# Retrieval stage of an eight-layer network: order of next key sums, transposes, pair choice and copy

**Profile.** One profiled execution on the slowest core, in us unless ns is written; L12 is line 12 of the kernel. 1 busy time (PEld: TensorE's weight loads), 2 busy tenths in 40 slices (PEclk: granted clock), 3 DMA queues, 4 the chain that ended last, 5 costly groups with the idle time before them and its releaser, 6 DMA issues. The chain is left out here.

```text
span 1994.9 us, 24443 instructions
## 1 busy us (share of the span) xinstructions
PE 1727.8 (87%) x8667; PEld 1305.8 (65%) x8667; DVE 1222.1 (61%) x2617; ACT 940.8 (47%) x1599; POOL 647.5 (32%) x493
## 2 busy tenths in 40 slices
PE   6996998999988887787788689939999399999998
PEld 3654645666654466666667266628888189999998
DVE  3556466777652477677776455674555776666666
ACT  2541235545453577677777222222221256655554
POOL 3630000000001244433344221015552066666664
PEclk7996999999998988888899889959999589999999
DMA  3003010000001000000000500000000311111000
GB/s 121 1 1 142 0 50 0 1 1 1 1 0 64 0 0 1 1 1 1 1 0 1 201 1 1 0 0 1 1 1 1 107 54 48 46 46 48 17 1 22
DMA packets 16183, 49.22 MB, mean 25 GB/s; under 512 B 3640, under 2 KB 4544, under 8 KB 14016
## 3 DMA queue, kind: packets, MB, share of 16 engines
q1 hardware_dynamic: 16064, 47.68, 6.8%
HBM read 46.62 MB, written 1.05 MB: 24 GB/s over the span
## 5 line engine op out<-in xcount | busy, mean ns | idle before, releaser
L2239 DVE SCALAR_TENSOR_TENSOR x_sb<-bank,SC_late_sb,x_sb 128x256 f32<-128x256 f32 x512 | 206.3, 477 | 128.7 <-PE bank L2170 128.7
L2275 POOL TENSOR_TENSOR l_a_lo_sb<-SC_late_sb,l_a_hi_sb 128x512 fp32r<-128x512 f32 x136 | 177.4, 1306 | 64.1 <-ACT SC_late_sb L2260 64.1
L1413 POOL MEMSET ctx_sb<- 90x2048 f32 x1 | 1.8, 1802 | 495.8 <-POOLq L820 495.8
L1427 POOL TENSOR_TENSOR WB_sb<-l_keyexp_sb 128x1035 f32<-128x1035 f32 x32 | 61.5, 1944 | 290.9 <-DVE WA_sb L1371 115.0
L2170 PE MATMUL bank<-l_w_hi_sb,l_a_hi_sb 128*128 128x256 f32 x544 | 153.7, 282 | 1.1 <-DVE x_sb L2234 1.1
L2170 PE MATMUL bank<-l_w_hi_sb,l_a_lo_sb 128*128 128x256 f32 x544 | 153.9, 283 | 0.0
L2170 PE MATMUL bank<-l_w_lo_sb,l_a_hi_sb 128*128 128x256 f32 x544 | 153.9, 283 | 0.0
L2255 ACT ACTIVATE SC_late_sb<-bank 128x512 f32<-128x512 f32 x136 | 80.2, 590 | 143.2 <-PE bank L2156 143.2
L1251 PE MATMUL bank<-grid_sb,simT_hi_sb 90*128 90x512 f32 x192 | 75.5, 479 | 62.4 <-issue 57.5
L2266 POOL TENSOR_TENSOR l_w_lo_sb<-WA_late_sb,l_w_hi_sb 128x512 fp32r<-128x512 f32 x68 | 88.4, 1301 | 116.9 <-DVE l_w_hi_sb L2192 116.9
L2156 PE MATMUL bank<-l_xT_hi_sb,l_w_hi_sb 128*128 128x512 f32 x272 | 107.5, 395 | 0.0
(11 more groups left out here) (415 smaller groups left out, 4655.3 us busy)
## 6 DMA issues: line engine op xcount, KB each, us to landing
WA_late_sb<-experts SPq DMA_DIRECT2D x68, 256.0 KB, 2.6
WB_sb<-l_gu SPq DMA_DIRECT2D x1, 5632.0 KB, 19.0
WB_sb<-l_dn SPq DMA_DIRECT2D x1, 3072.0 KB, 25.8
ctx_sb<-ctx SPq DMA_DIRECT2D x2, 1024.0 KB, 5.2
WB_sb<-l_w SPq DMA_DIRECT2D x2, 1024.0 KB
WA_sb<-l_wq SPq DMA_DIRECT2D x1, 2048.0 KB, 9.9
WA_sb<-l_wo SPq DMA_DIRECT2D x1, 2048.0 KB, 17.4
WB_sb<-l_up_e SPq DMA_DIRECT2D x1, 2048.0 KB, 9.8
```

What stands on the lines that cost most here:

```text
L1427: nc.gpsimd.tensor_tensor(pw[h - 6].rearrange("p (a b) -> p a b", b=K_NK), keyexp[t % 2][:, h - 6, r0:r0 + ROWS].unsqueeze(2).to_broadcast ...
L2239: last = nc.vector.scalar_tensor_tensor(k.x[:, t, :], src[:, m * D:(m + 1) * D], route[:, t, i - R_SHC:i - R_SHC + 1], k.x[:, t, :], ALU.m ...
L2275: nc.gpsimd.tensor_tensor(aT[1][:, i % R_AHEAD, ts], sq[:, g % 4, :], aT[0][:, i % R_AHEAD, ts].bitcast(F32), ALU.subtract).then_inc(a_lo_ ...
```

**Timings so far.**

| what | value |
|---|---|
| median of 3 runs | 1997.04 us (1994.45 to 1997.24) |
| profiled execution: its time, its span | 1997.01 us, 1994.9 us |
| busy over the whole span: PE, DVE, ACT, POOL | 87%, 61%, 47%, 32% |
| 880 to 940 us (inside the stage), busy of 60 us: PE, DVE, ACT, POOL | 45.89, 44.80, 43.99, 21.62 us |
| the same stretch, granted TensorE clock | 0.90 |
| first and last key sums of the stage | 682.4 and 1085.3 us |

**Computes.**

```python
h = act(jnp.einsum('btd,cd->btc', hidden_states, W_up) + b_up)
h = jnp.einsum('btc,pc->btp', h, W_down) + b_down
q = jnp.einsum('btp,rp->btr', h, W_q)
q = q.reshape(b, t, 2, N_HEADS, D_RETR // 2).transpose(2, 0, 1, 3, 4)
sim = jnp.einsum('pbthn,hkpn->pbthk', q, keys)
scores, idx = lax.top_k(sim, K_PER_HEAD)
sx, sy = (scores[0], scores[1])
...
all_scores = (sx[..., :, None] + sy[..., None, :]).reshape(b, t, N_HEADS, K_PER_HEAD * K_PER_HEAD)
...
sc, pk = lax.top_k(all_scores, K_PER_HEAD)
indices = jnp.take_along_axis(all_indices, pk, axis=-1)
de = down_embed[indices]
ue = up_embed[indices]
z = jnp.einsum('btd,bthkd->bthk', h, de)
z = act(z * jax.nn.softmax(sc, axis=-1))
out = jnp.einsum('bthk,bthkd->btd', z, ue)
```

**Modification.** In TensorE's program the z products of the next pass stay behind two heads of transposes, and the first two heads of the next key sums go from behind two to behind five. In VectorE's program the add of the pass before goes from behind the fifth product to behind the third (head 3), and the choice of the best pairs of the next tile from behind the second product to behind the fifth. ScalarE copies the transposed sum behind the third exponential in place of the second.

```diff
--- before.py
+++ after.py
@@ -1292,13 +1292,12 @@
                     turn_sims(t + 1)
                 if g:
                     output(g - 1)
-                accumulate(K_NH * g)
-                accumulate(K_NH * g + 1)
-                if g + 1 < NG:
-                    z_scores(g + 1)
-                    scores(g + 1, 0)
-                    scores(g + 1, 1)
-                for i in range(2, K_NH):
+                for i in range(K_NH):
+                    if i == 2 and g + 1 < NG:
+                        z_scores(g + 1)
+                    if i == 5 and g + 1 < NG:
+                        scores(g + 1, 0)
+                        scores(g + 1, 1)
                     accumulate(K_NH * g + i)
             output(NG - 1)
 
@@ -1398,11 +1397,14 @@
                     weighted(g, h)
                     if h == 7 and e == 1 and t + 1 < NT:
                         low_parts(t + 1)
+                    if h == 3 and g:
+                        add(g - 1)
+                if t + 1 < NT:
+                    if e == 0:
+                        best_keys(t + 1)
+                    else:
                         best_pairs(t + 1)
-                if g:
-                    add(g - 1)
-                if t + 1 < NT:
-                    best_keys(t + 1) if e == 0 else rounding(t + 1)
+                        rounding(t + 1)
             add(NG - 1)
 
         @block.gpsimd
@@ -1501,7 +1503,7 @@
                     key_exps(t + 1)
                 for h in HE:
                     exponentials(g, h)
-                    if h == 1 and g:
+                    if h == 2 and g:
                         turned(g - 1)
                 if e == 1 and t + 1 < NT:
                     high_parts(t + 1)
```

**Estimate beforehand.** The prediction took a ring of waits, run once in each of 16 passes, as the bound, with no engine full. Terms of -2.9 + 0.9 - 1.0 = -3.0 us a pass made -48 us, so 1949 us, range 1928 to 1972.

**After the run.** Faster: a run takes 2.8% less time than it did.

The changed kernel takes 1940.28 us (median of 4 runs, 1939.68 to 1941.89) against 1995.74 us for the kernel before in the same session (4 runs, 1993.99 to 1997.24): ratio 0.9724, 95% interval 0.9707 to 0.974, or 55.5 us less. The forecast was 1949 us, range 1928 to 1972.

What follows compares the result with a forecast made beforehand.

Steps and rivals of the forecast that it cites:

- The ring of waits: Retrieval stage, 16 passes: no engine full; next sums wait for DVE's add to free bank 0, then six heads' transposes follow.
- this start: Start of the next key sums: predicted at about the same moment as before, now set by the fifth transposed head.
- The term of the three transposes: Three heads of transposes move ahead of the sums into PE's idle time and leave the path: 2.9 us a pass less.
- the 3.1 us of the first two heads' sums: PE's sums of two heads after bank 0 is freed, ending at 861.78: 3.1 us in the pass read.
- The copy's term: ACT's copy (1.02 us), now between third and fourth exponential, gives back about 0.9 us a pass to DVE.
- the term it shared: Sums starting without idle time ahead, and choosing pairs behind all products: together estimated at 1.0 us a pass less.
- its rival for the other side: Fifth head's SiLU delays sums over 2 us, late choice of pairs holds up exponentials: about 2005 us; slower given 0.04.

**Why the prediction was right, and which of its terms were mis-sized.**

**The main cause.** ScalarE waited 72.1 us in the stage for eight heads of transposes that TensorE finished late, because TensorE had first stood idle until VectorE's add freed bank 0; the change took that wait down to 1.2 us. ScalarE's row shows what this is worth, as ScalarE is busy for the same time in both kernels (940.8 and 941.2 us over the whole span), so that every microsecond gained is one it no longer waits. Its waits inside the stage, from the view of waits, and the measured gains stand so:

| kernel | for TensorE, us | for VectorE, us | for GpSimd, us | sum | sum less that of before | measured less before |
|---|---|---|---|---|---|---|
| before | 88.1 | 21.1 | 0 | 109.2 | | |
| all of the change | 32.7 | 12.4 | 9.1 | 54.2 | -55.0 | -55.5 |
| TensorE's new order alone | 32.2 | 27.6 | 6.6 | 66.4 | -42.8 | -41.7 |
| early add alone | 34.5 | 31.8 | 4.3 | 70.6 | -38.6 | -38.3 |
| all but the new order | 43.7 | 9.3 | 3.3 | 56.3 | -52.9 | -54.5 |
| all but the early add | 41.4 | 5.9 | 4.3 | 51.6 | -57.6 | -59.0 |
| all but the late choice of pairs | 28.0 | 24.1 | 14.1 | 66.2 | -43.0 | -42.3 |
| all but the late copy | 24.5 | 13.0 | 15.4 | 52.9 | -56.3 | -55.8 |

(For TensorE: the waits of the copy for the transposes, of the exponentials for key sums and of the high parts for the turned similarities, 72.1 + 9.5 + 6.5 us before and 1.2 + 22.2 + 9.3 us after. For VectorE and GpSimd: the waits of the SiLUs for products and of the key exponentials for their arguments.) The ledger meets every measured difference within 1.6 us. In the stage ScalarE was busy 308.3 us before and 307.5 us after, which with the waits makes 417.5 of 421.9 us and 361.7 of 367.1 us. That the sums agree shows only that the waits are counted fully, for an engine with constant work must come out so; what the ledger tells is whom each variant has ScalarE wait for. Which of those waits gives way to which edit is what the variants show.

**The ring of waits was read rightly.** The prediction said that the next key sums start only when VectorE's add frees bank 0, that six heads of transposes follow, and that ScalarE's copy and third exponential wait for them. The waits before and after bear it out. The sums now start right behind the fifth head's transposes (834.62, sums at 835.42), with the add done at 833.72, as the prediction had it. It put this start at about the same moment as before; against ScalarE's row it came some 1.5 us sooner in the passes looked at, 2.23 us ahead of ScalarE's table load (837.65) in place of 0.78 us (sums at 858.66, load at 859.44).

**The term of the three transposes had about the right size for the order alone, in part by luck.** The prediction counted 2.9 us a pass. With TensorE's new order as the only edit the kernel took 1954.80 us, 41.7 us or 2.6 us a pass less than before. But the copy's wait for transposes fell by 54.8 us there (72.1 to 17.3), 3.4 us a pass, and ScalarE's waits for VectorE and GpSimd rose by 13.1 us (21.1 to 34.2): the fall is larger than the term, and the rise, which the prediction did not count, brought the two together.

**A gain that the prediction left out: TensorE's clock.** It took the 3.1 us of the first two heads' sums as given. In the kernel before, TensorE had been idle for 3.47 to 5.22 us at each of the 14 starts of a pass, and in 13 of them the granted clock over the first 1.9 us of sums was 0.50 to 0.64 (0.92 in one). At the start looked at after the change TensorE comes from transposes without a gap, the clock is 1.00, and the same sums take 1.9 us. With the new order alone the starts behind 1.04 us of idle time had 1.00 too, and those behind 4.26 to 4.30 us had 0.50. The clock of 0.50 is the lower of its two levels, 1.2 GHz, and 1.00 the upper, 2.4 GHz. Over the stage TensorE's busy time fell by 15.4 us for the same work (343.9 to 328.5 us). How much of this reached the end no run shows by itself, as every edit that takes away the idle time also brings the clock back.

**The transposes' gain is not the order's alone in the whole change.** The prediction gave the gain to the transposes and saw in the early add little more than a condition for it. With the early add as the only edit the gain was 38.3 us, nearly the same, and with all of the change but the new order the kernel took 1941.94 us, which the 1940.28 us of the full change can't be told from. With all but the early add it took 1937.43 us. Both edits do one thing: they let TensorE reach the third head's sums by about the time ScalarE ends its second exponential. One starts the row sooner, the other shortens what lies in it. The new order alone and the early add alone gain 41.7 and 38.3 us, and both together, with the late copy but without the late choice of pairs, gain 42.3 us: the second finds little left to take. In the full change each can be left out at no cost that the runs show. Leaving out both at once was not run. That the choice of pairs and the copy would then give all the rest is unlikely by the trace before: at seven of its 14 starts of a pass no choice of pairs stands ahead of the add, and 35.1 of the 72.1 us of ScalarE's wait for transposes lie behind these. Nor is ScalarE's row free of waits after the change: it still waits 54.2 us of the stage, and TensorE and VectorE are busy for 328.5 and 318.7 of the 367 us, against its own 307.5 us.

**The copy's term was wrong.** The prediction added 0.9 us a pass, 14 us in all, because the copy now stands between the third and the fourth exponential. With the copy put back one place the kernel took 1940.23 us against 1940.28 us. The copy (1.02 us) is in ScalarE's row once in either place, and the SiLUs stand behind both. The waits only changed their releaser: with the copy put back ScalarE waited 24.5 us for TensorE and 15.4 us for GpSimd, in place of 32.7 and 9.1 us.

**The choice of pairs made up nearly all of the term it shared.** The prediction gave it and a start of the sums without idle time together 1.0 us a pass, 16 us. The choice of pairs alone, put back in the changed kernel, cost 13.9 us (1954.21 us), since it held VectorE for 2.07 us, and in the pass looked at ScalarE waited 1.99 us for the product behind it; seven of the passes have it. This part does add to the others: with the gain of the new order alone it makes 41.7 + 13.9 = 55.6 us, against 55.5 us measured for all four edits, though no run had just these two.

**Why the total came near.** Without the 14 us for the copy, which did not exist, the prediction's sum would have been 62 us, 7 us more than was measured; with them it was 48 us, 7.5 us less. The wrong term for the copy thus took off what the transposes and the shared term had too much, and more: that the forecast lay so near is in part luck.

**A cost that the prediction left out.** It named GpSimd only in its rival for the other side. In the changed kernel VectorE's product for head 6 takes longer with the same operands. The groups of that product in the passes of the first half, before and after (count, busy us, mean ns):

```profile
L1377 DVE TENSOR_TENSOR WA_sb<-WA_sb,WB_sb 128x1024 f32<-128x1024 f32 x8 | 9.7, 1218 | 0.0
```

```profile
L1376 DVE TENSOR_TENSOR WA_sb<-WA_sb,WB_sb 128x1024 f32<-128x1024 f32 x8 | 15.9, 1986 | 0.0
```

In the passes of the second half the group of heads 6 and 7 went from 1214 to 1843 ns on average, 18.8 to 28.8 us. Together VectorE's busy time in these products grew by 16.2 us (28.5 to 44.7 us), nearly all of the 16.8 us by which it grew over the whole span. The timeline of the changed kernel shows when:

```profile
868.39 7.02 POOL L1441 TENSOR_TENSOR WA_sb<-WA_sb 128x1024 f32<-128x1024 f32 x3
...
873.33 1.28 DVE L1370 SCALAR_TENSOR_TENSOR SC_l_sb<-WB_sb,l_thr_sb,bank 128x1024 f32<-128x1024 f32 x1
...
874.52 1.98 DVE L1376 TENSOR_TENSOR WA_sb<-WA_sb,WB_sb 128x1024 f32<-128x1024 f32 x1
...
876.42 1.21 DVE L1376 TENSOR_TENSOR SC_l_sb<-SC_l_sb,WB_sb 128x1024 f32<-128x1024 f32 x1
```

GpSimd's three products end at 875.41 us. VectorE's product started at 874.52 us and ended at 876.50 us, 1.09 us behind GpSimd's end, where a free one takes 1.22 us: it ended as if it had made hardly any headway until GpSimd was done. Five of the eight such products started while GpSimd still ran; they took 1.67 to 2.98 us, and each ended 1.08 or 1.09 us behind GpSimd's end. In the kernel before, VectorE idled 4.6 us ahead of the third masking in the pass looked at (one of the second half), and came to its products only when GpSimd was done (GpSimd's end at 874.70, VectorE's first product at 876.73). How much of the 16.2 us came through to the end no run shows by itself.

**What to carry to other kernels.**

When several edits shorten one ring of waits, take an engine that has the same busy time in every variant, here ScalarE, and keep a ledger of whom it waits for in each; two edits that serve the same wait don't add up, and one of them alone may do. Instructions moved behind the work that another engine waits for (here the choice of pairs, 2.07 us behind the last products) paid in full here (13.9 us for seven passes), though the other edits had already taken the ring's long wait. Moving the copy by one place within ScalarE's row changed the time by 0.05 us: before giving such a move a price, ask whether the row as a whole gets longer. And an idle stretch can cost more than its own length: TensorE's first sums behind 3.66 us of idle time took 3.1 us in place of 1.9 us.

**What the runs showed of the hardware that was not expected.**

A VectorE multiplication of two SBUF tiles (1.22 us when alone) that starts while GpSimd multiplies SBUF tiles ends only behind GpSimd's instruction: in five of the eight passes of the first half it took 1.67 to 2.98 us and ended 1.08 or 1.09 us behind GpSimd's end (1.99 us on average over all eight). VectorE's masking, which has one tile in SBUF and one in PSUM, runs beside the same GpSimd instructions at its usual 1.28 us, as the line at 873.33 shows. The Trainium skill says this in "SBUF — State Buffer", section "Who interferes with whom": a VectorE instruction with two SBUF inputs contends with a GpSimd instruction that reads SBUF, the later of the two blocks until the other is done, and one with at most one SBUF input, outside the 2-port perf modes, does not contend. This trace agrees on both, with 1.99 against 1.22 us for the first and 1.28 us unchanged for the second.
